# More matmuls on zeros around the first two real matmuls of a transformer block

## The chip, the cores and the metric

The kernel runs on the 8 cores of one Trainium2 chip. Each core computes one of 8 batch entries with the same program, and the cores exchange nothing. The metric is the time on the device of the slowest core, in microseconds (us).

## The reference

For each batch entry, x is 256 tokens by 512 features, in fp32:

```python
q, k, v = x @ Wq, x @ Wk, x @ Wv                     # 512 x 512 each
attn = softmax(q @ k.T * 512 ** -0.5)
attn_out = attn @ v @ Wp + bp
cms_out = gelu(attn_out @ cW1 + cb1) @ cW2 + cb2 + one_hot(target)    # hidden 2048
modifier = gelu(concat(attn_out, cms_out) @ mW1 + mb1) @ mW2 + mb2    # hidden 2048
x = clip(x + cms_out + modifier, 0, 1)
h = gelu(x @ W_down[role] + b_down[role])            # 256 wide
y = x + h @ W_up[role] + b_up[role]
out = layernorm(y) * gamma[role] + beta[role]
```

## The kernel before

Activations lie features by tokens: a tile of 128 features by 256 tokens is the moving operand (256 columns), a 128x128 block of weights the stationary one. To keep the precision, each operand is split into a high part (a copy in fp32r, made by ScalarE, L266) and a low part (the rest, made by VectorE, L372), and each product is three matmuls: high by high, high by low, low by high (L535 to L537). 

The weights come in units of 128x2048: unit 0 is Wq, 1 is Wk, 2 is Wv, 3 is Wp, and then the layers of the two MLPs. SyncE's queue issues the transfers in order. Those of units 0 to 5 wait for no engine. Units 0 and 1 are cut into pieces, each with a semaphore: Wq into two of 256 columns and three of 512. The first two pieces of Wq are issued by ScalarE's queue ahead of its other work.

ScalarE and VectorE work through orders written out by hand. ScalarE's begins: split the pieces of Wq and x as they land, split Wk, copy the four tiles of Q out of PSUM, split both halves of unit 2 (`split(2, 0)`, `split(2, 1)`), and then copy the four tiles of K (k_pair). VectorE makes the low parts in nearly the same order.

TensorE's order is: warm-up matmuls on a tile of zeros (L552, into bank 7); Q, 48 matmuls in four rounds k of 12 (4 with the high half of x at L561, 4 with its low half at L561, 4 with the low half of the weights at L564); K, 48 matmuls (L535 to L537, on x_pair); the scores (the same lines, on k_pair and q_pair), which wait for the low half of each tile of K; then V, the transposes (L607), and so on. In round k = 0 of Q the first two matmuls (f = 0, 1) need the first piece of Wq, and the third (f = 2) the second piece. Bank 7 is one of K's banks, and K's first matmul into it overwrites what stands there.

The loop that the change touches:

Of the kernel before, what the change touches and what calls it, by code (L numbers as in the profile page):

```python
# [12 lines left out]
P = 128  # L13
VC, KC, QT = V // P, K // P, T // P
# [12 lines left out]
CB1, MB1, BP, CB2, MB2 = 0, HC, 2 * HC, 2 * HC + VC, 2 * HC + 2 * VC  # L27
COLS = 2 * HC + 3 * VC
DMA = 16
WARM_UP = 13  # L30

Q_BANK, K_BANK, S_BANK, V_BANK, PT_BANK = (0, 1, 2, 3), (4, 5, 6, 7), (0, 1), (2, 3), 4
O_BANK = HID_BANK = (5, 6, 7, 0)
# [9 lines left out]
def build_program():  # L43
# [18 lines left out]
    def sb(name, shape, dt):  # L62
        size = 4
        for n in shape[1:]:
            size *= n
        at = top[0]
        top[0] += (size + 31) // 32 * 32
        assert top[0] <= nc.sbuf_usable_end, (name, top[0])
        return nc.alloc_sbuf_tensor_at(name, shape, dt, offset=at)
# [26 lines left out]
    zeros = sb("zeros", [P, T], F32R)  # L96
# [24 lines left out]
    with ExitStack() as es:  # L121
# [5 lines left out]
        def tokens(i):  # L127
            return bank[i][:, 0:T]
# [64 lines left out]
        def span(u, j):  # L193

            at = slice(EDGES[u][j], EDGES[u][j + 1]) if u < FINE else slice(j * PIECE, (j + 1) * PIECE)
            return at, pieces_before(u) + j + 1
# [173 lines left out]
        def _(dve):  # L370
# [134 lines left out]
            def norm_gamma(q):  # L505
                dve.wait_ge(mv_done, q + 1)
                for _, at in PARTS[q]:
                    nc.vector.scalar_tensor_tensor(gam[:, q, at], bank[Y_BANK[q]][:, at], mv[:, q, 0:1], norm[:, 0, at],  # L508
                                                   ALU.subtract, ALU.mult).then_inc(yg_done, 1)
# [20 lines left out]
        def _(pe):  # L530
            mm = nc.tensor.matmul
# [7 lines left out]
            def weight(u, at, n):  # L539

                return w_hi[:, u % SPLIT_SLOTS, at:at + n], w_lo[:, u % SPLIT_SLOTS, at:at + n]

            def pair(t, k, at=0, n=T):
                return t[:, k, 0, at:at + n], t[:, k, 1, at:at + n]

            def ready(u, j):
                pe.wait_ge(split_lo, span(u, j)[1])


            pe.wait_ge(zeros_made, 1)  # L550
            for n in range(WARM_UP):
                mm(tokens(7), zeros[:, 0:P], zeros[:, :], start=True, stop=True)  # L552


            for k in range(VC):
                for i, (arrived, n) in enumerate(((x_hi[k], 1), (x_lo, k + 1))):
                    pe.wait_ge(arrived, n)
                    for f in range(VC):
                        if i == 0 and (f == 0 or k == 0 and f == VC // 2):
                            pe.wait_ge(split_hi, span(0, 0 if k == f == 0 else k + 1)[1])  # L560
                        mm(tokens(Q_BANK[f]), weight(0, k * V + f * P, P)[0], pair(XP, k)[i], start=k == 0 and i == 0, stop=False)  # L561
                ready(0, k + 1)
                for f in range(VC):
                    m = mm(tokens(Q_BANK[f]), weight(0, k * V + f * P, P)[1], pair(XP, k)[0], start=False, stop=k == VC - 1)  # L564
                    if k == VC - 1:
                        m.then_inc(q_done, 1)
# [223 lines left out]
```

## Time and profile before

| | |
|---|---|
| median of 3 runs | 170.2 us (169.62 to 170.84) |
| profiled execution, whole time | 170.35 us |
| span of its slowest core (6), first to last instruction | 168.6 us |
| spans of all cores | 166.6 to 168.6 us |
| PE busy on core 6 | 157.7 us, 94% |
| mean DMA rate on core 6 | 168 GB/s |

The span is what the views of the profile divide up; the whole time is 1.75 us longer than the longest span. Engines in the views: PE is TensorE's matmul, DVE VectorE, ACT ScalarE. A matmul's recorded duration includes its way through the array, so the rate is read from the starts of successive matmuls.

### The profile page before, as it was taken

What the parts mean: (1) busy time and instruction counts of PE and PEld (TensorE: products, weight loads), DVE (VectorE), ACT (ScalarE), POOL (GpSimd) and SP (SyncE); (2) the same over time, 40 slices, a digit from 0 to 9 for tenths busy, and PEclk for the clock granted to TensorE, in tenths of its full rate; (3) what the DMA queues carried; (4) which work ended last, traced back from release to release, by engine and by line L of the source; (5) the groups of instructions that cost most, each with busy time, mean ns of one, the idle gap of its engine ahead of it and who ended that gap; (6) DMA issues with size and microseconds to landing.
All of it is one profiled execution on the core that took longest, in us unless ns stands there. A gap on an engine that the chain in (4) does not pass through costs nothing.

```text
span 168.6 us, 3515 instructions; the slowest of 8 cores (166.6 to 168.6 us)
## 1 busy us (share of the span) xinstructions
PE 157.7 (94%) x1247; PEld 154.7 (92%) x1247; DVE 102.0 (60%) x164; ACT 92.8 (55%) x161; POOL 8.5 (5%) x19
## 2 busy tenths in 40 slices
PE   6399999999999999999999999999999999999940
PEld 6299997899999999999999999999999999999920
DVE  2286676895699655555569296317661676168264
ACT  3275746567999475756265695416661766123300
POOL 2000000000000000000000000282000000000021
PEclk9999999999999999999999999999999999999998
DMA  7799999987469854475342947457000000000003
GB/s 97 231 312 322 343 346 332 342 305 249 161 225 326 286 202 132 167 251 185 120 198 56 346 144 268 188 235 200 4 0 0 6 0 0 0 4 0 0 2 124
DMA packets 6096, 28.29 MB, mean 168 GB/s; under 512 B 960, under 2 KB 1984, under 8 KB 3136
## 3 DMA queue, kind: packets, MB, share of 16 engines
q1 hardware_dynamic: 5472, 25.98, 45.7%
q0 software_dynamic: 320, 1.84, 3.3%
q10 hardware_dynamic: 288, 0.26, 0.8%
q8 instruction: 10, 0.16, 0.4%
q14 instruction: 6, 0.05, 0.1%
HBM read 27.55 MB, written 0.52 MB: 166 GB/s over the span
## 4 chain that ended last, share of the span: by engine, by line
PE 89%; DMA 3%; DVE 3%; issue 2%; ACT 1%; DVEq 1%; ACTq 0%
PE bank L535 27%; PE bank L536 27%; PE bank L537 27%; DMA raw<-front_weights 3%; PE bank L561 3%; PE bank L564 2%; PE bank L713 1%; DVE ln_stats L499 1%; PE bank L731 1%; DVE w_lo L372 1%; DVE y_gamma L508 1%; DVEq L121 0%; PE bank L607 0%; ACT v_pair L266 0%; PE bank L737 0%
## 5 line engine op out<-in xcount | busy, mean ns | idle before, releaser
L372 DVE TENSOR_TENSOR w_lo<-raw,w_hi 128x1024 fp32r<-128x1024 f32 (+2 forms) x55 | 60.7, 1126 | 16.6 <-ACT w_hi L266 15.3
L266 ACT ACTIVATE w_hi<-raw 128x1024 fp32r<-128x1024 f32 (+2 forms) x55 | 52.6, 982 | 5.0 <-DMA raw<-front_weights 4.0
L536 PE MATMUL bank<-attn_pair,w_hi 128*128 128x256 f32 x128 | 36.1, 282 | 0.0
L537 PE MATMUL bank<-attn_pair,w_lo 128*128 128x256 f32 x128 | 36.1, 282 | 0.0
L535 PE MATMUL bank<-attn_pair,w_hi 128*128 128x256 f32 x128 | 36.1, 282 | 0.0
L535 PE MATMUL bank<-hidden_pair,w_hi 128*128 128x256 f32 x128 | 36.0, 281 | 0.0
L536 PE MATMUL bank<-hidden_pair,w_hi 128*128 128x256 f32 x128 | 36.0, 281 | 0.0
L537 PE MATMUL bank<-hidden_pair,w_lo 128*128 128x256 f32 x128 | 35.9, 281 | 0.0
L341 ACT ACTIVATE hidden_pair<-bank,cols 128x256 fp32r<-128x256 f32 x32 | 15.4, 481 | 35.9 <-PE bank L537 35.9
L372 DVE TENSOR_TENSOR hidden_pair<-hidden,hidden_pair 128x256 fp32r<-128x256 f32 x32 | 14.0, 439 | 29.4 <-ACT hidden L342 29.4
L537 PEld LDWEIGHTS bank<-attn_pair,w_lo 128*128 128x128 f32 x128 | 24.4, 191 | 0.0
L536 PEld LDWEIGHTS bank<-attn_pair,w_hi 128*128 128x128 f32 x128 | 24.4, 191 | 0.0
L535 PEld LDWEIGHTS bank<-attn_pair,w_hi 128*128 128x128 f32 x128 | 24.4, 190 | 0.0
L537 PEld LDWEIGHTS bank<-hidden_pair,w_lo 128*128 128x128 f32 x128 | 24.2, 189 | 0.0
L536 PEld LDWEIGHTS bank<-hidden_pair,w_hi 128*128 128x128 f32 x128 | 24.2, 189 | 0.0
L535 PEld LDWEIGHTS bank<-hidden_pair,w_hi 128*128 128x128 f32 x128 | 24.1, 188 | 0.0
L536 PE MATMUL bank<-cms_pair,w_hi 128*128 128x256 f32 x72 | 20.3, 282 | 0.0
L535 PE MATMUL bank<-cms_pair,w_hi 128*128 128x256 f32 x72 | 20.3, 281 | 0.0
L537 PE MATMUL bank<-cms_pair,w_lo 128*128 128x256 f32 x72 | 20.1, 279 | 0.0
L342 ACT ACTIVATE hidden<-bank,cols 128x256 f32<-128x256 f32 x32 | 15.3, 479 | 0.0
L537 PEld LDWEIGHTS bank<-cms_pair,w_lo 128*128 128x128 f32 x72 | 13.6, 190 | 0.0
L535 PEld LDWEIGHTS bank<-cms_pair,w_hi 128*128 128x128 f32 x72 | 13.6, 189 | 0.0
(112 smaller groups left out, 191.8 us busy)
## 6 DMA issues: line engine op xcount, KB each, us to landing
raw<-weights SPq DMA_DIRECT2D x22, 1024.0 KB, 5.5
raw<-front_weights SPq DMA_DIRECT2D x7, 256.0 KB, 7.0
x<-xT SPq DMA_DIRECT2D x4, 128.0 KB, 6.0
raw<-front_weights ACTq DMA_DIRECT2D x2, 128.0 KB, 4.3
out<-result SPq DMA_DIRECT2D x1, 256.0 KB, 2.0
out<-result SPq DMA_DIRECT2D x2, 128.0 KB, 1.8
cols<-bias_cols SPq DMA_DIRECT2D x1, 22.0 KB, 10.2
tags<-code_role SPq DMA_DIRECT2D x1, 1.0 KB, 9.8
```

Of the source, the lines that this page charges most:

```text
L266: nc.scalar.activation(dst, src, ACT.Copy, **more).then_inc(done, 1)
L341: nc.scalar.activation(HP[:, s % H_SLOTS, 0, :], src, ACT.Gelu, bias=bias)
L342: nc.scalar.activation(hid[:, s % 4, :], src, ACT.Gelu, bias=bias).then_inc(act_done, 1)
L372: nc.vector.tensor_tensor(dst, src, part.bitcast(F32), ALU.subtract).then_inc(done, 1)
L499: nc.vector.bn_stats(stats[:, q, :], bank[Y_BANK[q]][:, :]).then_inc(st_done, 1)
L508: nc.vector.scalar_tensor_tensor(gam[:, q, at], bank[Y_BANK[q]][:, at], mv[:, q, 0:1], norm[:, 0, at], ALU.subtract, ALU.mult).then_inc(yg ...
L535: mm(dst, w[0], a[0], start=first, stop=False)
L536: mm(dst, w[0], a[1], start=False, stop=False)
L537: return mm(dst, w[1], a[0], start=False, stop=last)
L561: mm(tokens(Q_BANK[f]), weight(0, k * V + f * P, P)[0], pair(XP, k)[i], start=k == 0 and i == 0, stop=False)
L564: m = mm(tokens(Q_BANK[f]), weight(0, k * V + f * P, P)[1], pair(XP, k)[0], start=False, stop=k == VC - 1)
L713: mm(bank[Y_BANK[q]][:, f * P:(f + 1) * P], ZP[:, f, 1 - i, q * P:(q + 1) * P], ident_r[:, :], start=False, stop=False)
```

## The change

The warm-up grows from 13 matmuls on zeros to 24, and 10 more on the same operands, into the same bank, are issued between the second real matmul and the third, ahead of the wait for the second piece of Wq. No wait is added or moved.

```diff
-WARM_UP = 13
+WARM_UP, REWARM = 24, 10
...
             pe.wait_ge(zeros_made, 1)
-            for n in range(WARM_UP):
-                mm(tokens(7), zeros[:, 0:P], zeros[:, :], start=True, stop=True)
+            def warm(count):
+                for n in range(count):
+                    mm(tokens(7), zeros[:, 0:P], zeros[:, :], start=True, stop=True)
+
+            warm(WARM_UP)
...
             for k in range(VC):
                 for i, (arrived, n) in enumerate(((x_hi[k], 1), (x_lo, k + 1))):
                     pe.wait_ge(arrived, n)
                     for f in range(VC):
+                        if i == k == 0 and f == VC // 2:
+                            warm(REWARM)
                         if i == 0 and (f == 0 or k == 0 and f == VC // 2):
                             pe.wait_ge(split_hi, span(0, 0 if k == f == 0 else k + 1)[1])
                         mm(tokens(Q_BANK[f]), weight(0, k * V + f * P, P)[0], pair(XP, k)[i], start=k == 0 and i == 0, stop=False)
```

## Rows read from the trace of the kernel before

**Rows 1.** Spans and mean granted clock of each core.

```profile
core 0: 168.5 us, clock 0.996
...
core 6: 168.6 us, clock 0.996
core 7: 166.7 us, clock 0.990
```

**Rows 2.** The page: busy time, and the clock in 40 slices of 4.2 us.

```profile
PE 157.7 (94%) x1247; PEld 154.7 (92%) x1247; DVE 102.0 (60%) x164; ACT 92.8 (55%) x161; POOL 8.5 (5%) x19
...
PEclk9999999999999999999999999999999999999998
```

**Rows 3.** Core 6, chain that ended last: start, us, what.

```profile
1.50 5.78 DMA raw<-front_weights
7.37 0.42 ACT w_hi L266
```

**Rows 4.** Core 6, PE by time: start, us, instructions xcount [idle before <-releaser].

```profile
1.61 3.11 PE L552 MATMUL bank<-zeros 128*128 128x256 f32 x13 [1.61 <-DVE zeros L380]
...
4.60 0.77 PE L561 MATMUL bank<-x_pair,w_hi 128*128 128x256 f32 x2
...
7.93 1.62 PE L561 MATMUL bank<-x_pair,w_hi 128*128 128x256 f32 x6 [2.56 <-ACT w_hi L266]
...
10.20 1.91 PE L561 MATMUL bank<-x_pair,w_hi 128*128 128x256 f32 x8
...
12.76 1.57 PE L561 MATMUL bank<-x_pair,w_hi 128*128 128x256 f32 x8
...
14.64 1.11 PE L561 MATMUL bank<-x_pair,w_hi 128*128 128x256 f32 x8
...
16.05 0.28 PE L535 MATMUL bank<-x_pair,w_hi 128*128 128x256 f32 x1
```

**Rows 5.** Core 7, PE by time.

```profile
5.70 1.62 PE L561 MATMUL bank<-x_pair,w_hi 128*128 128x256 f32 x6 [0.17 <-ACT w_hi L266]
...
7.97 1.91 PE L561 MATMUL bank<-x_pair,w_hi 128*128 128x256 f32 x8
...
10.24 1.10 PE L561 MATMUL bank<-x_pair,w_hi 128*128 128x256 f32 x8
...
19.96 0.36 PE L535 MATMUL bank<-k_pair,q_pair 128*128 128x256 f32 x1 [1.05 <-DVE k_pair L372]
```

**Rows 6.** Core 4, PE by time; then stretches: us, PE busy, PEclk, DMA, GB/s.

```profile
6.22 0.47 PE L561 MATMUL bank<-x_pair,w_hi 128*128 128x256 f32 x2 [1.50 <-ACT w_hi L266]
7.78 0.94 PE L561 MATMUL bank<-x_pair,w_hi 128*128 128x256 f32 x6 [1.09 <-ACT w_hi L266]
...
8.00:9.00 1.00, 1.00 (x9) 0.88 0.92 280
...
12.00:13.00 1.00, 1.00 (x10) 0.92 0.97 336
```

**Rows 7.** Core 2, PE by time.

```profile
7.72 1.62 PE L561 MATMUL bank<-x_pair,w_hi 128*128 128x256 f32 x6 [1.08 <-ACT w_hi L266]
...
9.99 1.51 PE L561 MATMUL bank<-x_pair,w_hi 128*128 128x256 f32 x8
```

**Rows 8.** ACT, the split of unit 2, on cores 7, 6, 0; PE on core 6.

```profile
17.02 2.01 ACT L266 ACTIVATE w_hi<-raw 128x1024 fp32r<-128x1024 f32 x2 [1.89 <-DMA raw<-weights]
...
17.38 2.01 ACT L266 ACTIVATE w_hi<-raw 128x1024 fp32r<-128x1024 f32 x2 [0.21 <-DMA raw<-weights]
...
17.61 2.01 ACT L266 ACTIVATE w_hi<-raw 128x1024 fp32r<-128x1024 f32 x2 [0.60 <-DMA raw<-weights]
...
21.73 0.28 PE L535 MATMUL bank<-k_pair,q_pair 128*128 128x256 f32 x1
```

**Rows 9.** PE by time: first score on core 0, last of K on core 7.

```profile
21.58 0.28 PE L535 MATMUL bank<-k_pair,q_pair 128*128 128x256 f32 x1
...
18.64 0.28 PE L537 MATMUL bank<-x_pair,w_lo 128*128 128x256 f32 x1
```

## The prediction

> **What bounds the kernel now.** First the spans and clocks of the cores. The time is that of the slowest core: cores 6 and 0 end at 168.6 and 168.5 us, core 7 at 166.7 [rows 1]. All eight run the same program, so the reader should ask which stage makes the 1.9 us between core 6 and core 7. The page of core 6 then shows TensorE (PE) busy for 94% of the span [rows 2], and its chain of waits begins with the transfer of the first weights to 7.28 us and the copy of the second piece of Wq, and stays on PE almost to the end [rows 3]. A shift of PE early on is thus carried to the end. That can be checked on every core from the start of the score products, the first work on k_pair: it is at 21.73 us on core 6, 21.58 on core 0 and 19.96 on core 7 [rows 8, 9], and from there to the end of the span are 146.9, 146.9 and 146.7 us. The cores differ ahead of the scores, and nowhere behind.
>
> Then the matmuls of that first stretch, in order of time. On core 6 the groups that begin at 10.20 and 12.76 us lie 2.56 us apart, and between them are 12 matmuls (8 of L561 and 4 of L564): 0.213 us each. From 14.64 us the same 12 take until 16.05: 0.1175 us each [rows 4]. That is 256 columns at 1.2 and at 2.4 GHz. The groups of 8 have three lengths: 1.91 us all slow (from 10.20), 1.11 all fast (from 14.64), and 1.57 from 12.76, a little over half slow: there the clock rose, at about 13.8 us. On core 7 the group of 8 from 7.97 us takes 1.91 and that from 10.24 takes 1.10, so the clock rose between them [rows 5]. On core 2 the group from 9.99 takes 1.51, half of it slow: it rose at about 10.9 [rows 7]. What PE did before: on core 6 it stood idle for 2.56 us and then ran without a gap from 7.93, 5.9 us before the rise; on core 2 it ran without a gap from 7.72, 3.2 us before it [rows 4, 7].
>
> The clock row of the page says 9 in these slices [rows 2], although core 6 starts its matmuls 0.213 us apart until 13.8 us. I go by the starts. Only core 4 has the change in its clock column: 0.88 from 8 to 9 us and 0.92 from 12 to 13 us, so it fell to 1.2 GHz at about 8.76 and rose at 12.16, and its starts agree [rows 6]. (The Trainium skill, "TensorE: Matmul & The Clock Gate", Part 1, the caveats on traces, says that single clock events of a trace are not to be trusted and are to be checked against durations. By the clock row as it stands there would be no slow stretch to remove, and the added matmuls could only cost; that is the rival "nothing to gain" below.)
>
> Last, the floor: what would end last if PE were fast all the way. On core 7 the last matmul of K starts at 18.64 us and PE then waits 1.05 us, until 19.96, for the low half of k_pair [rows 5, 9]. That follows from ScalarE: its two splits of unit 2 (Wv) begin when the transfer lands, at 17.02 us, take 2.01 us, and only then come the copies of K [rows 8]. From the start of this split to the scores are 2.94 us. The same split begins at 17.38 on core 6 and at 17.61 on core 0, the latest of all [rows 8]. I expect it there after the change too: the transfers of units 2 to 5 wait for no engine.
>
> **The change, part by part.** It adds 11 matmuls on zeros ahead of the first real one, and 10 between the second real one and the third. All 36 matmuls ahead of the third now form one run from 1.61 us without a gap, as 24 slow ones end at 1.61 + 24 x 0.213 = 6.7 us, and the first piece is there at 4.5 us on core 6 and at 6.22 on core 4 [rows 4, 6].
>
> The cost: 21 x 0.213 = 4.5 us if all are slow, 21 x 0.1175 = 2.5 us if all are fast. It lies first in the idle time ahead of the third matmul. With the clock never up, the third starts at 1.61 + 36 x 0.213 = 9.3 us. It now starts at 7.93 on core 6 and at 5.70 on core 7 [rows 4, 5], so it would be 1.4 and 3.6 us late.
>
> The gain: when does the clock rise? The trace of before has no such long run on zeros, so I bound it with the runs that have no gap: 3.2 us (core 2) and 5.9 us (core 6) from the start of the run to the rise [rows 4, 7]. From 1.61 us that is a rise between 4.8 and 7.5 us. Zeros do count: on core 4 the 13 zero matmuls were all that PE had done, and the two real ones at 6.22 took 0.47 us together, against 0.77 on core 6 [rows 4, 6]. Rise at 4.8: 15 slow, 21 fast, third matmul at 7.3 us. Rise at 7.5: 27.7 slow, 8.3 fast, third at 8.5. On cores 6 and 0 the second piece is there at about 7.8 [rows 3], so the third starts between 7.9 and 8.5.
>
> From there PE has 94 matmuls to the scores (48 of Q less 2, 48 of K). Core 7 shows their fast pace with all losses: 71 steps from 10.24 to 18.64 us, 0.1183 each [rows 5, 9]. So PE is through at 8.5 + 94 x 0.1183 = 19.6 us at the latest, against 21.7 now. (With a third at 9.3 us but a fast clock from there it would be 20.4.) Both are below or at the floor: split + 2.95 us gives 20.33 on core 6, 20.56 on core 0, 19.97 on core 7. PE's lateness on core 7 is swallowed by its wait of 1.05 us. I therefore take the floor for all cores. The third matmul late also makes q_pair late, at most at 8.5 + 46 x 0.1183 = 13.9 us plus 1.2 us of copies, ahead of the landing at 17.0; nothing else is queued behind.
>
> The sum: core 0 was 168.5, its scores move from 21.58 to 20.56: 167.5. Core 6: 168.6 - (21.73 - 20.33) = 167.2. Core 7 stays at 166.7, and the other five, at the floor or 0.2 us from it already, lie between. The slowest is 167.5 where it was 168.6: minus 1.1 us. The profiled execution took 170.35 us, 1.75 over its span, so 169.25; the median shown is 170.2 and the profiled run lies near it, so I say 169.2. The bounds of the term: with every split at 17.02 the slowest core has 19.97 + 146.9 = 166.9, which gives 168.6; with one at 18.2, as far above the latest as the latest is above the earliest, 21.15 + 146.9 gives 169.8.
>
> (The same page of the Trainium skill, Part 1, speaks against work on this: it says that the number of slow matmuls at the start varies from run to run, and that the ramp costs less than 1% of a typical span. An estimate by that page is under 1.7 us here, so no better than 168.7; the trace, with 1.1 us, agrees.)
>
> **The rivals.** (1) *The longer run does not lift the clock, the warm-up only delays.* For it: core 7 ran from 1.61 us with a wait of just 0.17 us, and was still slow at 7.97 [rows 5]. Against it: that run had a gap and the new one has none, and core 4 rose on zeros alone. Its price: third at 9.3, rise 5.9 us later at 15.2, 27.7 slow and 66.3 fast matmuls, scores at 23.0 us; on core 0 that is 168.5 + 1.5 = 170.0, and the time 171.7, slower than before by 0.9%. It decides from a rise later than 12.2 us: there 13.8 slow matmuls put the scores at 21.73, where they are on core 6 now. (2) *The clock rises and falls again.* Core 4 fell at 8.76 after waits of 1.50 and 1.09 us and stayed low for 3.4 us [rows 6], in which 16 matmuls run and not 29: 1.5 us. Third at 8.5, scores at 21.1: 168.0, time 169.8. The new gaps are at most about half a us, so it is unlikely. (3) *Nothing to gain*: in other executions the slowest core is late through its transfers, not its clock; a split at 18.6 us puts the scores at 21.6 and leaves 170.2. The spread of landings here, 17.02 to 17.61, speaks against it. (4) *All landings early*: 168.6 or, against a slower execution of before, over 1% faster.
>
> **How the numbers follow.** Forecast (floor at the landing of unit 2, 168.6 to 169.8) 0.70; rival 4 reaching beyond 1% 0.12; rival 2 0.05; rival 3 0.06; rival 1 0.07. The range goes a little below the first bound and up to rival 3: 168.3 to 170.2 us. About 1% (1.7 us) is what a measurement can tell from no change, and the forecast of 0.6% is within it. Faster by over 1% (below 168.5): rival 4 and the lower edge of the forecast, 0.2. Slower by over 1% (above 171.9): the harder half of rival 1, 0.05. The rest, 0.75, within 1%.
>
> **What would show it.** Right: every core's third matmul between 7.3 and 8.5 us, starts 0.118 apart from there, PE waiting for k_pair ahead of the scores on all cores, scores at the split of unit 2 plus 2.95 us, spans within about 0.7 us of each other, the slowest near 167.4. Wrong: slow starts behind the 10 added matmuls (rivals 1, 2), or a landing of unit 2 far from 17.3 us (rivals 3, 4). The forecast also fails if the scores come at the floor but the distance from there to the end is no longer 146.7 to 146.9 us.

## The result and the profile after

The changed kernel takes 169.18 us, the median of 21 runs, against 170.20 for the kernel before, also of 21. The ratio is 0.9947, with a 95% interval from 0.9931 to 0.9964 (it compares the executions in the faster of two states of the chip and leaves out three after and one before that took 185 to 188 us). The change brings 0.5%, which is less than the 1% that the prediction took as what a measurement can tell, and is clear only because of the number of runs. The profiled execution took 169.44 us, with a span of 167.7. The spans of the cores now lie within 0.8 us of each other, where they lay within 2.0 [rows 1]:

```profile
core 0: 167.0 us, clock 0.995
core 1: 167.1 us, clock 0.996
core 2: 167.7 us, clock 0.988
core 3: 166.9 us, clock 0.995
core 4: 167.0 us, clock 0.996
core 5: 166.9 us, clock 0.995
core 6: 167.1 us, clock 0.990
core 7: 167.1 us, clock 0.988
```

PE by time on core 6, which was the slowest core before (line numbers have moved: the zeros are L553, Q is L566 and L569):

```profile
1.60 5.38 PE L553 MATMUL bank<-zeros 128*128 128x256 f32 x24 [1.60 <-DVE zeros L380]
...
6.82 0.40 PE L566 MATMUL bank<-x_pair,w_hi 128*128 128x256 f32 x2
...
7.05 1.35 PE L553 MATMUL bank<-zeros 128*128 128x256 f32 x10
...
8.24 0.88 PE L566 MATMUL bank<-x_pair,w_hi 128*128 128x256 f32 x6
8.95 0.63 PE L569 MATMUL bank<-x_pair,w_lo 128*128 128x256 f32 x4
...
9.42 1.11 PE L566 MATMUL bank<-x_pair,w_hi 128*128 128x256 f32 x8
...
12.26 1.11 PE L566 MATMUL bank<-x_pair,w_hi 128*128 128x256 f32 x8
```

Below, "slow" and "fast" are matmuls that start 0.213 and 0.1175 us apart. The 24 zeros take 5.22 us from the first to the next group, 0.217 each, so all were slow. The two real ones take 0.40 us where they took 0.77 [rows 4], and the ten zeros start every 0.12 us. The clock rose at about 6.8 us, where it rose at 13.8. The groups of 8 shown take 1.11 us, the length of fast matmuls. On core 0 the run from 1.61 reaches the real matmuls at 5.97 us:

```profile
5.97 0.40 PE L566 MATMUL bank<-x_pair,w_hi 128*128 128x256 f32 x2
```

24 fast matmuls would take 2.82 us; the run took 4.36, which by this sum makes 16 slow matmuls (1.54 / 0.0955). The sum counts one or two too many, because the first matmul of the run takes 0.35 us until the second starts, on every core. The starts of the single matmuls in the trace lie 0.213 us apart until 4.73 us and 0.1175 from 4.90, so the clock rose at about 4.8 us. Read in this way the eight cores rose between 4.8 and 6.8 us. Core 2 is the slowest core now. These are PE's last of K and first of the scores, and ScalarE's split of unit 2:

```profile
19.16 0.28 PE L537 MATMUL bank<-x_pair,w_lo 128*128 128x256 f32 x1
21.12 0.36 PE L535 MATMUL bank<-k_pair,q_pair 128*128 128x256 f32 x1 [1.68 <-DVE k_pair L372]
```

```profile
18.17 2.01 ACT L266 ACTIVATE w_hi<-raw 128x1024 fp32r<-128x1024 f32 x2 [2.54 <-DMA raw<-weights]
```

PE is through K at 19.3 us and then waits 1.68 us, because unit 2 landed at 18.17. All eight cores now have such a wait, 0.45 us the shortest. It is what the late cores did not have before (they went from K to the scores without one [rows 8, 9]), and it is where the rest of what the fast clock gives went: core 6 now ends K 2.2 us earlier than before (19.39 against 21.62 for its last matmul) and starts the scores 1.2 us earlier.

### The profile page after: what moved, and what is told of

It is laid out like the page before. It is cut to its first block, busy times and chain, and to the rows that moved or that the text cites. A ratio compares the mean times of both kernels' runs of the same rounds, so it can differ in the third digit from the quotient of the medians.

```text
span 167.7 us, 3557 instructions; the slowest of 8 cores (166.9 to 167.7 us)
## 1 busy us (share of the span) xinstructions
PE 157.8 (94%) x1268; PEld 155.2 (93%) x1268; DVE 101.7 (61%) x164; ACT 92.3 (55%) x161; POOL 8.5 (5%) x19
## 4 chain that ended last, share of the span: by engine, by line
PE 81%; DMA 7%; DVE 4%; SPq 3%; issue 2%; ACT 1%; DVEq 1%; ACTq 0%
PE bank L535 26%; PE bank L536 26%; PE bank L537 26%; DMA raw<-weights 7%; SPq L202 2%; DVE w_lo L372 1%; SPq L208 1%; PE bank L718 1%; DVE ln_stats L499 1%; ACT w_hi L266 1%; PE bank L736 1%; DVE y_gamma L508 1%; DVEq L121 0%; ACT v_pair L266 0%; PE bank L742 0%
```

## The experiments

Twelve kernels ran, each timed in five rounds against the kernel before on the same chip.

**How much warm-up, and where.** Four runs change only the two counts.

```diff
-WARM_UP, REWARM = 24, 10
+WARM_UP, REWARM = 0, 0      # e1_none
+WARM_UP, REWARM = 24, 0     # e2_w24
+WARM_UP, REWARM = 13, 10    # e3_w13_r10
+WARM_UP, REWARM = 40, 10    # e4_w40_r10
```

No zeros at all:

> No matmul on zeros at all (0 and 0 in place of 24 and 10). My theory: the clock rises only in a long run without a gap, and the 13 matmuls of before were too few on most cores to help, so without them each core rises 3 to 6 us after its second piece, as cores 0 and 6 did before. Slowest core's scores at 21.6 to 22.2 us, no wait for k_pair on the late cores, time 170.2 to 170.8 us, 0 to 0.4% over the kernel before. Rival (the 13 had already kept most cores from a much later rise, the clock counts them across the gaps): scores at 22.5 or later on several cores, time above 171 us.

Measured: 170.07 us, ratio 0.9999 (0.9982 to 1.0016). The 13 matmuls of the kernel before brought nothing to its time that this interval can tell, and the time is just below the range expected. In the profile core 4 is the slowest with 168.7 us; its clock rose at about 13.5 us, and it went from K to the scores at 21.73 us without a wait:

```profile
8.13 1.62 PE L566 MATMUL bank<-x_pair,w_hi 128*128 128x256 f32 x6 [1.52 <-ACT w_hi L266]
...
12.96 1.36 PE L566 MATMUL bank<-x_pair,w_hi 128*128 128x256 f32 x8
...
21.73 0.28 PE L535 MATMUL bank<-k_pair,q_pair 128*128 128x256 f32 x1
```

Only the 24:

> 24 matmuls on zeros ahead, none behind the second real one. In the changed kernel all cores had risen by 6.8 us, which is within the run of 24 and 2. My theory: the 24 do the work; all cores are fast at the third matmul (starts 0.118 apart), scores at the split of unit 2 plus 2.95 us, time 169.2 us, the same as the changed kernel within 0.3. Rival (the 10 are needed, or the clock falls again in the wait for the second piece, 0.3 to 1.5 us on some cores): a core shows starts 0.213 apart for some 3.4 us behind the third matmul, its scores at 20.6 to 21.5, time 169.3 to 169.9.

Measured: 169.22 us, ratio 0.9962 (0.9945 to 0.9979). The theory held, and the ten are not needed. All cores were fast from the third matmul on but core 7, which had no wait for its pieces and whose third and fourth were slow still (its clock rose at 7.7 us). They stayed fast through waits longer than those of the changed kernel; core 3 waited 1.66 us for a piece and its next 8 matmuls took 1.19 us:

```profile
10.48 1.19 PE L566 MATMUL bank<-x_pair,w_hi 128*128 128x256 f32 x8 [1.66 <-ACT w_hi L266]
```

The 13 and the ten:

> The old 13 ahead and the 10 new ones between. 25 matmuls in all ahead of the third. My theory (a run without a gap is what counts): cores whose first piece lands by 4.6 us have a run from 1.61 us to at least 6.9 and rise by about 6.8; cores with a wait for the first piece start a new run at up to 6.2 us and rise later, at 8 to 12 us. Third matmul at 7 to 8.3 us. Slowest core's scores at 20.5 to 21.3, time 169.2 to 169.9. Rival (the 24 are what counts, and the 10 without them do nothing): some core rises at 13 to 14 us, scores at 21.6, time 170.2.

Measured: 169.40 us, ratio 0.9963 (0.9947 to 0.9978). So either half of the change alone brings its whole gain, as far as these intervals tell. The theory's time held, but its detail did not: no core rose at 8 us or later. The latest clear case is core 3, at about 7.7 us, just behind the start of its third matmul (7.41), and on core 1 the rise lies somewhere in a wait that ended at 7.99. Core 2, with a wait of 1.43 us ahead of its first real matmul, was fast already, on its 13 zeros:

```profile
6.08 0.48 PE L566 MATMUL bank<-x_pair,w_hi 128*128 128x256 f32 x2 [1.43 <-ACT w_hi L266]
```

16 more:

> 40 and 10: 16 more than in the changed kernel, which are fast by then, 16 x 0.1175 = 1.9 us of PE. My theory: PE had 0.45 to 1.7 us of wait for k_pair to give ahead of the scores, so those are used up first and the rest shows. Third matmul at 9.3 to 10.1 us, PE is through K at 20.4 to 21.2, scores at 20.4 to 21.2 on all cores, the wait for k_pair gone on most; time 169.2 to 169.8, 0.0 to 0.6 over the changed kernel. Rival (no slack, PE's lateness is passed on in full): plus 1.9 us, 171.1. Second rival (later work eats any lateness): 169.2 and the distance from scores to end 1 us shorter.

Measured: 170.38 us, ratio 1.0012 (0.9996 to 1.0028), 1.2 us above the changed kernel. The form of the theory held (part of the 1.9 us is swallowed), its size did not: the time lies 0.6 us above the range. Core 4:

```profile
1.60 7.65 PE L553 MATMUL bank<-zeros 128*128 128x256 f32 x40 [1.60 <-DVE zeros L380]
...
9.09 0.40 PE L566 MATMUL bank<-x_pair,w_hi 128*128 128x256 f32 x2
...
10.51 0.88 PE L566 MATMUL bank<-x_pair,w_hi 128*128 128x256 f32 x6
...
21.51 0.28 PE L537 MATMUL bank<-x_pair,w_lo 128*128 128x256 f32 x1
21.63 0.28 PE L535 MATMUL bank<-k_pair,q_pair 128*128 128x256 f32 x1
```

The starts of the single matmuls lie 0.213 us apart until 7.50 us, 27 steps counted with the first, and the clock rose at about 7.6 us. On core 6 of this run it rose at 4.5 us, behind 13 slow steps. Core 4's rise is later than any in the profile of the changed kernel and than my bound of 7.5 us, so the third matmul came at 10.51 and not by 10.1, and from there 94 x 0.1183 = 11.12 us lead to 21.63, to the hundredth where the scores start. No wait is left, and 0.4 of the 0.6 us above the range are this (scores at 21.63 and not by 21.2). The slowest core (168.7) is another: core 0, whose unit 2 landed at 19.09 us. Two kinds of core can end last here, those with a late clock and those with a late landing, and both are near 168.6.

**What holds the scores.** In the prediction I put the floor down to ScalarE, which has both splits of unit 2 ahead of its copies of K. Two runs move the copies between the splits.

```diff
             split(2, 0)
-            split(2, 1)
             for f in range(VC):
                 act.wait_ge(k_done, f + 1)
                 copy(KP[:, f, 0, :], tokens(K_BANK[f]), k_hi)
+            split(2, 1)
```

> The changed kernel, and ScalarE copies the four tiles of K between the two splits of unit 2, not behind both (VectorE's order has been this all along). My theory of the floor (the scores wait for k_pair, that for ScalarE's two splits of unit 2, those for the landing): with one split of 1.06 us taken out of that way, the scores start as soon as PE is through K, at 19.0 to 20.1 us, no or little wait for k_pair, on cores with a late landing of 18.2 us at 20.2. But VectorE takes the maxima behind its split of unit 3, which ends at 23.4 to 24.4 us whatever the scores do, so most of the gain comes back as a wait of the transposes for probs of 0.2 to 0.9 us. Time 168.8 to 169.2, 0 to 0.4 under the changed kernel. Rival (nothing but the copies of K holds PE): scores and transposes both earlier by 0.5 to 1.0, time 168.2 to 168.6.

Measured: 169.16 us, ratio 0.9926 (0.9907 to 0.9945), which overlaps with that of the changed kernel. The time is in the range expected, but the scores hardly moved. On core 3, ScalarE first, then VectorE and PE:

```profile
17.68 1.07 ACT L266 ACTIVATE w_hi<-raw 128x1024 fp32r<-128x1024 f32 x1 [1.58 <-DMA raw<-weights]
18.65 1.38 ACT L266 ACTIVATE k_pair<-bank 128x256 fp32r<-128x256 f32 x4
```

```profile
18.85 1.23 DVE L372 TENSOR_TENSOR w_lo<-raw,w_hi 128x1024 fp32r<-128x1024 f32 x1 [1.71 <-ACT w_hi L266]
19.99 1.41 DVE L372 TENSOR_TENSOR k_pair<-bank,k_pair 128x256 fp32r<-128x256 f32 x4
```

```profile
20.56 0.35 PE L535 MATMUL bank<-k_pair,q_pair 128*128 128x256 f32 x1 [1.01 <-DVE k_pair L372]
```

The copies of K start 0.9 us earlier, 0.97 us behind the start of the split and not 1.91, and the scores still come 2.88 us behind it, where they came 2.95: of the second split, 1 us long, 0.07 us was what the scores waited for, and so it is on all eight cores (2.87 or 2.88). VectorE stands in the way: it takes the low part of the first half of unit 2 (1.23 us) ahead of the low parts of K, and can start it only when ScalarE's first split is done. So my theory of the floor had its length right and its cause wrong for all but 0.07 us. The kernel before with the same edit:

> The kernel before (13 matmuls on zeros, none between) with the same new place for the copies of K. On its late cores PE was not through K before 21.6 us, so the copies never made it wait there: the theory says 170.0 to 170.2, no change, as the slowest core decides. Rival (the order on ScalarE is what costs, with or without the clock): 169.6 or below.

Measured: 170.54 us, ratio 1.0012 (0.9992 to 1.0032): no change, as late cores there do not wait. (170.54 is above the range in us; the kernel before had 170.28 on this chip.) That this order alone gives nothing was expected by both causes.

The next run has the low parts of K first on VectorE too:

```diff
-            split(2, 0)
             for f in range(VC):
                 dve.wait_ge(k_hi, f + 1)
                 lo(KP[:, f, 1, :], tokens(K_BANK[f]), KP[:, f, 0, :], k_lo)
+            split(2, 0)
             split(2, 1)
```

> The runs with the copies of K between ScalarE's splits showed that my naming of the floor was wrong: the scores did not move, they still came 2.87 us behind the start of the split of unit 2. The new theory: it is VectorE, which takes the low part of the first half of unit 2 (1.23 us) ahead of the low parts of K. In this run VectorE takes the low parts of K first. Scores at 18.8 to 19.8 us, right behind K, no wait of over 0.3 us for k_pair; but the maxima stay behind the split of unit 3, at 23.4 to 24.4, and a wait of 0.3 to 1 us for probs appears at the transposes. Time 168.9 to 169.3, no better than the changed kernel. Rival (scores still 2.9 us behind the start of the split): neither engine's order, but the landing itself in some other way.

Measured: 169.45 us, ratio 0.9957 (0.9943 to 0.9971). The new cause is shown: on core 1 unit 2 was split from 17.98 us, and the scores started 2.01 us later and not 2.9. On cores 3, 5 and 7 they followed K without a wait; on core 0, whose unit 2 landed at 18.31 us, 0.67 us of it was left. What is gained is lost again at once, at another place than I had expected, and the time is 0.15 us above its range. PE on core 1:

```profile
19.99 0.36 PE L535 MATMUL bank<-k_pair,q_pair 128*128 128x256 f32 x1 [0.17 <-DVE k_pair L372]
...
23.43 0.47 PE L535 MATMUL bank<-w_hi,x_pair 128*128 128x512 f32 x1 [0.34 <-DVE w_lo L372]
...
27.25 0.63 PE L612 MATMUL bank<-ident,probs 128*128 128x128 f32 x4
```

V now waits for its own weights (0.16 to 0.75 us on the eight cores), and the transposes stand at 26.5 to 27.4 us as in the changed kernel (26.6 to 27.6).

**Against the work behind the scores.** VectorE takes the maxima of the scores behind its low part of the first half of unit 3. With the softmax ahead of it on both engines, and the copies of K between the splits as above:

```diff
 scalar:
-            split(3, 0)
             for q in range(QT):
                 act.wait_ge(max_done, q + 1)
...
+            split(3, 0)
             split(3, 1)
 vector:
-            split(3, 0)
             for q in range(QT):
                 dve.wait_ge(s_done, q + 1)
...
+            split(3, 0)
```

> As the run with the copies of K between the splits, and the softmax moved ahead of the splits of unit 3 on both engines. If the split of unit 3 is what holds the maxima, they come right behind the scores, at 22.3 to 23.2 us in place of 23.5 to 24.4, and the transposes start without a wait at 25.6 to 26.6. Time 168.4 to 168.8. Rival (ScalarE's two splits then stand in front of the copies of V and of the transposed probabilities, and PE waits there instead): transposes early, but the matmuls on probsT_pair no earlier, time 169.0 to 169.4.

Measured: 168.79 us, ratio 0.9912 (0.9893 to 0.9930), the best ratio of all, though its interval overlaps that of the run with the copies alone on the same chip (0.9907 to 0.9945). The time is in the range expected, the way there is not: the scores stood at 19.66 to 20.54 us and the transposes at 26.1 to 27.0. The one difference in the waits of PE is that one is gone which a core of the changed kernel has when its scores are early and unit 3 is late; core 0 there:

```profile
26.70 0.63 PE L612 MATMUL bank<-ident,probs 128*128 128x128 f32 x4 [0.32 <-DVE probs L413]
```

No core of this run has it. The run with the copies alone agrees: on core 3, its slowest, the transposes start 6.74 us behind the scores, and on the other seven 6.44 or 6.45, as on all eight cores of this run. That this is the whole of the gain is a reading of the profiles and not shown by a run.

With ScalarE's later splits moved as well:

```diff
             split(3, 0)
-            split(3, 1)
             act.wait_ge(v_done, 1)
...
-            split(4, 0)
+            split(3, 1)
             act.wait_ge(v_done, 2)
             copy(VP[:, 0, 1, :], bank[V_BANK[1]][:, :], v_hi)
+            split(4, 0)
```

> As the run before, and ScalarE takes its second split of unit 3 behind the copy of the transposed probabilities and its first split of unit 4 behind the second copy of V. If the rival of the run before holds, this one regains it: matmuls on probsT_pair 0.5 to 1.0 us earlier than in the changed kernel, time 168.2 to 168.7, at or below the run before. If the transfers of units 3 and 4 are the next floor, both runs stand at 168.8 to 169.2.

Measured: 169.28 us, ratio 0.9939 (0.9923 to 0.9956), a miss: a new wait of 0.41 or 0.42 us on every core, for the low part of the attention's output. It goes back to VectorE's low part of unit 4, which stands ahead of those of the output in VectorE's order and now waits for ScalarE's late split. On core 1, VectorE and PE:

```profile
31.32 1.23 DVE L372 TENSOR_TENSOR w_lo<-raw,w_hi 128x1024 fp32r<-128x1024 f32 x1 [0.19 <-ACT w_hi L266]
32.46 1.41 DVE L372 TENSOR_TENSOR o_pair<-bank,o_pair 128x256 fp32r<-128x256 f32 x4
```

```profile
33.03 0.36 PE L535 MATMUL bank<-o_pair,w_hi 128*128 128x256 f32 x1 [0.42 <-DVE o_pair L372]
```

Both new orders together (that of the low parts of K and that of the softmax), the changed kernel as a control, and both orders with 24 and no further zeros ran side by side:

> VectorE's low parts of K first, and the softmax ahead of the splits of unit 3 on both engines. Scores at 18.8 to 19.8. V needs both halves of unit 2, which VectorE has at the landing plus about 5.2 us, 22.2 to 23.0, so PE waits up to 0.8 us there, and the transposes start 0.3 to 0.8 us earlier than in the changed kernel. Time 168.3 to 168.8. Rival (VectorE's total work since the landing is the bound, whatever its order): transposes at 26.5 to 27, time 168.9 to 169.2.

> The changed kernel itself, as a control beside the three others on the same chip: 169.2 us, ratio to the kernel before 0.993 to 0.996; every core fast at the third matmul, scores 2.95 us behind the start of the split of unit 2.

> As the run with both new orders, with 24 matmuls on zeros and none between. PE is now closer to the bound, so ten fast matmuls (1.2 us) less could show on cores whose second piece is early: scores up to 1 us earlier there. The theory (cores with late transfers decide) says the same time as the run with the ten, within 0.3, 168.2 to 168.8. Rival (the ten keep the clock up in the wait for the second piece): slow starts behind the third matmul on some core, 169 or more.

Measured: both orders 168.97 us, ratio 0.9932 (0.9920 to 0.9945); the control 169.32, ratio 0.9961 (0.9941 to 0.9981); both orders with 24 and none 168.95, ratio 0.9932 (0.9916 to 0.9949). The control repeats the result within the intervals. Its scores come 2.95 us behind the split again. The run with both orders is 0.35 us faster than the control, with intervals that just touch, and misses its range; its rival was right. The third misses its range in us as well (168.2 to 168.8), but not its claim, the same time as the run with the ten. On core 0 the scores are through early, but V waits for the second half of its own weights:

```profile
23.64 0.47 PE L535 MATMUL bank<-w_hi,x_pair 128*128 128x512 f32 x1 [0.65 <-DVE w_lo L372]
```

VectorE has three jobs between the landing of unit 2 and V (two low parts of 1.23 us, the low parts of K), and in the orders tried here the order chooses which of them PE waits for. The ten zeros make no difference here either. Which of the reordered versions is fastest is open: 0.9912 and 0.9932 come from different chips, and their intervals overlap.

## Why the prediction was right, and which step was not

Said: 169.2 us, in 168.3 to 170.2; measured 169.18. Faster by 0.5%, in the case within 1%, which had 0.75. That the two times agree to 0.02 us is luck: the profiled execution took 169.44 us, and two terms of its sum were off by 0.56 and 0.3 us with opposite signs (below).

- *The cores differ by their clock, ahead of the scores.* Shown: with the long run all cores are fast by the third matmul, and the spans draw together at the level that the early cores had before.
- *The rise comes 3.2 to 5.9 us into the run, third matmul between 7.3 and 8.5.* 3.2 to 5.2 us in the profile after, third matmul at 7.38 to 8.24 us. Both bounds were a little too narrow: the run with 40 zeros has rises from 2.9 to 6.0 us into the run, that with the softmax ahead from 2.9 to 6.1.
- *PE is through K by 19.6 us.* 19.1 to 19.9; core 1, the latest, lost some tenths in waits for pieces. It cost nothing under the wait that follows.
- *The scores come 2.95 us behind the start of the split of unit 2, on every core.* They did, on all eight. But **the step that gave the reason failed**: "That follows from ScalarE: its two splits of unit 2". Two chains of nearly the same length end there. ScalarE's (two splits, the first copy of K) ends last, but by 0.07 us only; right behind it stands VectorE's, one split of ScalarE and one low part, 1.06 + 1.23 us. With the second split out of the way the distance went from 2.95 to 2.87 us, and with VectorE's low part out of the way too, to 2.00. The trace of before had the rows for it, and I read only ScalarE's split. Core 7, VectorE and ScalarE:

```profile
18.18 1.23 DVE L372 TENSOR_TENSOR w_lo<-raw,w_hi 128x1024 fp32r<-128x1024 f32 x1 [2.02 <-ACT w_hi L266]
19.39 1.66 DVE L372 TENSOR_TENSOR k_pair<-bank,k_pair 128x256 fp32r<-128x256 f32 x4
```

```profile
18.93 1.19 ACT L266 ACTIVATE k_pair<-bank 128x256 fp32r<-128x256 f32 x4
```

The forecast of the time did not need the reason, since neither chain was changed.
- *The landings, 17.02 to 17.61 us.* Here they were 16.83 to 18.17, and 19.09 once in a later run. The latest of this profile lies 0.56 us behind the latest of before and just under my bound of 18.2; the 19.09 does not. That the landing decides is read from the 2.95 us on every core; no run moved a landing to show it.
- *From the scores to the end 146.7 to 146.9 us.* 146.6 to 146.8 on seven cores, and the slowest, core 2, has 146.6 where the sum took 146.9; so its span came out at 167.7 and not at 168.0, against 167.5 forecast. The rows had a sign of it: core 7, which waits ahead of the scores, had 146.7, and cores 6 and 0, which did not, 146.9. On core 0 it is 147.2, where the wait of 0.32 us for probs appeared because its scores were early. It is the next wait in line, and I had not named it.
- *Rival 1, that a longer run does not lift the clock:* did not occur on any core in any profile with 24 zeros or more; all were fast by 8.1 us. *Rival 2, that it falls again:* not either in these, through waits up to 1.66 us. *Rival 3, that nothing is to gain:* refuted by the result. The prediction also puts the clock row taken as it stands under this rival, though it works out only late transfers; the runs with and without zeros side with the starts of the matmuls. The landings do decide in the changed kernel, though. *Rival 4, all landings early:* did not occur.
- The Trainium skill ("TensorE: Matmul & The Clock Gate", Part 1) says that the ramp costs less than 1% of a typical span and that the number of slow matmuls varies from run to run. The traces agree on the second: in one execution with 40 zeros the cores had between 13 and 27 slow matmuls. On the first they agree for the time, where the whole gain was 0.5%, but not for TensorE alone: on core 6 of the kernel before, the 27 real matmuls from 7.93 to 13.81 us took 5.88 us where fast matmuls take 3.17, and these 2.7 us are 1.6% of its span.

## What to carry to other kernels

A warm-up brought something here when it went on until the clock had risen (2.9 to 6.1 us into the run, by the core); whether it must also lead into the real work without a gap is not shown, as cores were fast behind a gap in some executions and fell in others. It is free only as far as a wait for something else lies behind it: here 36 matmuls ahead of the third real one were covered and 52 were not. Where the time is that of the slowest of several cores, look for what differs between them, and where the late ones catch up with the early ones; that place is the next floor. Before putting a wait down to an engine, check the other engine that works on the same tiles: two chains of the same length look alike in a sum, and moving one of them shows the other.

## What the runs showed of the hardware that I had not expected

- The old warm-up, a run of 3.1 us, was worth nothing to the time (ratio 0.9999 without it), though it did lift the clock of single cores (core 4 of the kernel before, cores 2 and 5 of the run with 13 and 10).
- With nothing different between the cores but the moment, the clock rose anywhere from 4.5 to 7.7 us, in one and the same execution (cores 7 and 6 of the run with the softmax ahead). Cores of one kernel are not alike in this.
- Matmuls on zeros raise the clock, and it held through waits of 1.37 and 1.66 us in the run with 24 zeros, while core 4 of the kernel before fell after waits of 1.50 and 1.09 us [rows 6]. Two cores of the kernel before with the copies of K moved did the same: fast at the third matmul, behind 13 zeros and waits of 1.96 and 2.58 us, then 16 slow matmuls, with a granted clock of 0.50 from 10 to 11 us on core 2 and from 9 to 10 us on core 4. These three came behind 13 zeros; ahead of the scores no core fell behind 24 or more. What decides stays open here.
- The clock column said 1.00 in the stretches read ahead of a core's first fall, whatever the starts of its matmuls said: on core 0 of the changed kernel from 1.96 to 4.73 us, where they start 0.213 us apart, as on core 6 of the kernel before from 8 to 13 us.
